# Reordering all engines' slots of a linear-attention and FFN layer, and moving the third layernorm's statistics from ScalarE to VectorE

### Which function is being tuned?

```python
# x: (16, 2048, 1024) fp32; per head h of 16, width 64
n = layernorm(x)
q, k, v = n @ Wq[h], n @ Wk[h], n @ Wv[h]
qf, kf = elu(q) + 1, elu(k) + 1
kv, z = kf.T @ v, kf.sum(rows)                 # over a whole sequence
ctx = (qf @ kv) / (qf @ z + 1e-6)
x = x + layernorm(concat(ctx) @ Wo)            # second layernorm
h = layernorm(x) @ weight @ aux1 @ aux2        # third layernorm
x = x + layernorm(tanh(h + bias))              # fourth layernorm
```

### What was edited?

The statistics of the third layernorm are now taken by VectorE right behind x1 (two bn_stats and a bn_aggr) in place of ScalarE's square with accumulation. Beside it the slots are rearranged: the second sequence's last key tiles move from s = 8..11 to s = 6..9, two query steps share slots s = 4 and 5, the second key-value product is spread over s = 13 to 15 with the ScalarE and VectorE copies interleaved, the scaling of query features is done in two halves in two slots, GpSimd's norm1 stands behind shift4 in stage B, the halves of the weight products are released one by one, the FFN product alternates between two PSUM tiles in the last ten tiles, and wk and the identity come in fp32 through the sync queue and are cast on VectorE.

```diff
 def k_tile(T):
-    return T - 4 if B0 + 8 <= T < B0 + 12 else None
+    return T - 2 if B0 + 6 <= T < B0 + 10 else None
...
+def scale_at(T):
+    s = T - B0
+    if T in (21, 22):
+        return 0, T - 21
+    return (s // 4 + 1, s % 4 - 2) if 0 <= s < 28 and s % 4 >= 2 else None
+
+def kv_at(T):
+    s = T - B0
+    if T < B0:
+        return 0, [2 * (T - 19), None, 2 * (T - 19) + 1] if 19 <= T < 23 else [None] * 3
+    return 1, {12: [None, None, 0], 13: [1, None, 2], 14: [3, None, 4], 15: [5, 6, 7]
+               }.get(s, [None] * 3)
...
 # gpsimd
             def norm3(g, before):
-                e.wait_ge(a_s3, g + 1)
-                small(rstd(2, r3_s[j][:], ss_s[j][:, 1:2], 1.0 / D))
+                e.wait_ge(v_s3, g + 1)
+                small(rstd(2, r3_s[j][:], ag3_s[j][:, 1:2], 1.0))
...
-                if k_tile(T + 1) is not None:
+                if T < B0 and k_tile(T + 1) is not None:
                     norm1(k_tile(T + 1))
...
                     shift4(s - 3)
+                if T >= B0 and k_tile(T + 1) is not None:
+                    norm1(k_tile(T + 1))
                 if b_tile(T) is not None:
                     norm3(s, lambda: mean4(s - 2) if s >= 2 else None)
...
 # vector
+            def stats3(g):
+                j = g % 2
+                e.wait_ge(v_x1, g + 1)
+                if g >= 2:
+                    e.wait_ge(g_xn2, g - 1)
+                e.bn_stats(bn3_s[j][:, 0:6], x1_b[g % 5][:, 0:512])
+                e.bn_stats(bn3_s[j][:, 6:12], x1_b[g % 5][:, 512:1024]).then_inc(v_b3, 1)
+                e.wait_ge(v_b3, g + 1)
+                e.bn_aggr(ag3_s[j][:], bn3_s[j][:]).then_inc(v_s3, 1)
...
                 if b_tile(T) is not None:
                     resid(s)
-                if T >= B0 and q_at(T) is not None:
-                    qf(q_at(T))
...
+                    stats3(s)
...
+                if q_at(T):
+                    qf(q_at(T)[0])
+                if scale_at(T) is not None:
+                    scale_q(*scale_at(T))
...
                 if b_tile(T - 3) is not None:
                     finish(s - 3)
...
-                b = den_at(T - 2)
-                if b is not None:
-                    scale_q(b)
...
 # scalar
-            def square3(g):
...
-                e.activation(junk(), x1_b[g % 5], AF.Square, bias=nm1_s[:, g:g + 1],
-                             accum_out=ss_s[j][:, 1:2]).then_inc(a_s3, 1)
```

More of the change, by code:

```diff
@@ L33, in k_tile @@
         return T
-    return T - 4 if B0 + 8 <= T < B0 + 12 else None
+    return T - 2 if B0 + 6 <= T < B0 + 10 else None
 def q_at(T):
+    s = T - B0
     if 11 <= T < 23:
-        return T - 11
-    return T - 16 if 28 <= T < 48 else None
+        return [T - 11]
+    if s in (4, 5):
+        return [2 * s + 4, 2 * s + 5]
+    return [s + 8] if 8 <= s < 24 else []
 def den_at(T):
@@ L48, in den_at @@
         return 0
-    if s == 13:
-        return 4
-    return s // 4 + 1 if s >= 0 and s % 4 == 0 and s <= 24 and s != 12 else None
+    return s // 4 + 1 if s % 4 == 0 and 0 <= s <= 24 else None
+def scale_at(T):
[4 more added lines that the diff above has]
+def kv_at(T):
+    s = T - B0
+    if T < B0:
+        return 0, [2 * (T - 19), None, 2 * (T - 19) + 1] if 19 <= T < 23 else [None] * 3
+    return 1, {12: [None, None, 0], 13: [1, None, 2], 14: [3, None, 4], 15: [5, 6, 7]
+               }.get(s, [None] * 3)
 def b_tile(T):
@@ L78, in build_nc @@
     wv_b = A("wv_b", [128, D], BF16)
+    eye_f = A("eye_f", [128, 128], F32)
     eye_b = A("eye_b", [128, 128], BF16)
@@ L105, in build_nc @@
     junk_b = A("junk_b", [128, D], BF16)
-    bias_b = xb_b[NSTAGE % 3]
+    bias_b = xb_b[(NSTAGE + 1) % 3]
     den_s = A("den_s", [16, 512], F32)
@@ L119, in build_nc @@
     ag_s = [A(f"ag_s{i}", [128, 2], F32) for i in range(2)]
+    bn3_s = [A(f"bn3_s{i}", [128, 12], F32) for i in range(2)]
+    ag3_s = [A(f"ag3_s{i}", [128, 2], F32) for i in range(2)]
     sw_s = [A(f"sw_s{i}", [128, 1], F32) for i in range(2)]
@@ L143, in ps_att, with ps_ffn @@
         return PS_G if g > NT and g % 2 else PS_A
+    def ps_ffn(g):
+        return PS_K if g >= NG - 10 and g % 2 else PS_H
     def ps_den(b):
@@ L162, in build_nc @@
         s_out = [sem(f"out_stored{i}") for i in range(5)]
-        s_w = {n: sem(f"loaded_{n}") for n in ("eye", "wk", "wq", "wv", "a1", "a2")}
+        s_w = {n: sem(f"loaded_{n}") for n in ("eye", "wq", "wv", "a1", "a2")}
         s_ta = [sem(f"xn_transposed{i}") for i in range(2)]
@@ L178, in build_nc @@
         v_const = sem("dve_const")
+        v_w = sem("dve_eye_wk")
         v_bn = sem("dve_bn")
@@ L189, in build_nc @@
         v_x1 = sem("dve_x1")
+        v_b3 = sem("dve_bn3")
+        v_s3 = sem("dve_stats3")
         v_y = sem("dve_y")
@@ L201, in build_nc @@
         a_s2 = sem("act_ss2")
-        a_s3 = sem("act_ss3")
         a_t = sem("act_tanh")
@@ L223, in xb_index @@
         def xb_index(g):
-            return NSTAGE + 1 + g
+            return NSTAGE + 2 + g
         def wait_xb(e, n):
@@ L234, in _, with load_first @@
         def _(e):
+            def load_first():
+                e.dma_start(out=eye_f[:], in_=eye_d).then_inc(s_w["eye"], 16)
+                e.dma_start(out=xb_b[0][:], in_=wk_d).then_inc(s_xb[0], 16)
             def stage(n):
@@ L237, in stage @@
                     e.wait_ge(g_w, n - 2)
-                src = wt_d if n < NCH else wo_d
-                e.dma_start(out=xb_b[n % 3][:], in_=src[rows(n % NCH), :]).then_inc(s_xb[n % 3], 16)
+                elif n == 2:
+                    e.wait_ge(v_w, 2)
+                src, i = wt_d if n < NCH else wo_d, n + 1
+                e.dma_start(out=xb_b[i % 3][:], in_=src[rows(n % NCH), :]).then_inc(s_xb[i % 3], 16)
             def load_bias():
@@ L243, in load_bias @@
                 e.dma_start(out=bias_b[:], in_=bias_d.broadcast_to([128, D])
-                            ).then_inc(s_xb[NSTAGE % 3], 16)
+                            ).then_inc(s_xb[(NSTAGE + 1) % 3], 16)
             def load_b(g):
@@ L248, in load_b @@
                 if g < 2:
-                    e.wait_ge(g_w, n - 2)
+                    e.wait_ge(g_w, NSTAGE - 1 + g)
                 elif g == 2:
-                    e.wait_ge(v_p, NCH)
+                    e.wait_ge(v_p, 2 * NCH)
                 else:
@@ L294, in store @@
                 e.dma_start(out=y_d[rows(g), :], in_=x1_b[g % 5]).then_inc(s_out[g % 5], 16)
+            load_first()
             for n in range(3):
@@ L369, in centre @@
                 settle()
-                wait_xb(e, n)
+                wait_xb(e, n + 1)
                 dst = big_wt if n < NCH else wo_b
-                e.tensor_scalar(chunk(dst, n % NCH, D), xb_b[n % 3][:], nw_s[j][:], 1.0,
+                e.tensor_scalar(chunk(dst, n % NCH, D), xb_b[(n + 1) % 3][:], nw_s[j][:], 1.0,
                                 ALU.add, ALU.mult).then_inc(g_w, 1)
@@ L424, in norm3 @@
                                 ALU.mult, ALU.add).then_inc(g_xn2, 1)
-            load("eye", eye_b[:], eye_d)
-            load("wk", wk_b[:], wk_d)
             e.memset(pw_s[:], -0.5).then_inc(g_const, 1)
@@ L473, in k_feat @@
                     e.wait_ge(s_ta[g % 2], 16 * (t // 2 + 1))
-                if g == 0:
-                    e.wait_ge(s_w["wk"], 16)
-                else:
+                if g:
                     e.wait_ge(*k_free[0])
@@ L523, in kv_piece @@
                 for h in range(2):
-                    if c:
+                    if n:
                         e.wait_ge((a_kv, v_kv)[h], n)
@@ L529, in q_half @@
             def q_half(i, h):
[L530 to L535, removed]
+                if i == 0 and h == 0:
+                    e.wait_ge(s_w["a1"], 16)
+                    e.wait_ge(g_w, NCH)
+                if i:
+                    e.wait_ge(v_q, 2 * i - 1 + h)
                 for k in range(NCH):
@@ L539, in q_half @@
                            chunk(big_wt, k, D)[:, h * 512:(h + 1) * 512], k == 0, k == NCH - 1)
-                if h:
-                    r.then_inc(p_qp, 1)
+                r.then_inc(p_qp, 1)
             def p_half(i, h):
[L544 to L549, removed]
+                if i == 0:
+                    e.wait_ge(s_w["a2"], 16)
+                    e.wait_ge(v_q, 2 * NCH)
+                else:
+                    e.wait_ge(v_p, 2 * i - 1 + h)
                 for k in range(NCH):
@@ L553, in p_half @@
                            chunk(a2_b, k, D)[:, h * 512:(h + 1) * 512], k == 0, k == NCH - 1)
-                if h:
-                    r.then_inc(p_pp, 1)
+                r.then_inc(p_pp, 1)
             def q_step(i):
@@ L601, in attend @@
                 r.then_inc(p_a, 1)
[L603 to L615, removed]
@@ L617, in _, with ffn_half @@
-            e.wait_ge(s_w["eye"], 16)
+            def ffn_half(g, h, b):
+                if h == 0:
+                    e.wait_ge(s_t2[g % 2], 16 * (g // 2 + 1))
+                    if g == 0:
```

(185 more changed lines are left out.)

### What did one profiled run look like?

The page is one execution under the profiler, slowest core; times in us unless marked ns, Lnnn a source line. Parts: engine busy times, 40 slices in busy tenths (PEclk is TensorE's granted clock), DMA queues, the critical chain, the costliest instruction groups (busy, mean ns, idle before and its releaser), DMA issues.

```text
span 545.8 us, 9413 instructions; the slowest of 8 cores (541.5 to 545.8 us)
## 1 busy us (share of the span) xinstructions
PE 403.7 (74%) x2624; PEld 190.3 (35%) x2624; DVE 268.7 (49%) x307; ACT 318.9 (58%) x462; POOL 312.4 (57%) x524
## 2 busy tenths in 40 slices
PE   0345797777748777888697799666987988978751
PEld 0344454433323333433243344322432433433320
DVE  2444567656766653544656555352644454343121
ACT  1666578854635353677567587834757665555541
POOL 4677675652422456656777766623676666665643
PEclk9999999998979997999898999967998998989977
DMA  8999984425453366847564745641474584774331
GB/s 213 217 257 251 262 251 154 154 61 162 121 108 86 92 195 140 221 147 193 136 212 102 211 117 176 142 130 19 104 248 119 154 216 154 152 239 116 114 99 77
DMA packets 80419, 86.24 MB, mean 158 GB/s; under 512 B 55280, under 2 KB 63472, under 8 KB 80368
## 3 DMA queue, kind: packets, MB, share of 16 engines
q1 hardware_dynamic: 73104, 63.85, 42.7%
q10 hardware_dynamic: 4608, 16.78, 9.2%
q0 software_dynamic: 2656, 5.01, 6.3%
HBM read 60.88 MB, written 16.91 MB: 143 GB/s over the span
## 4 chain that ended last, share of the span: by engine, by line
issue 23%; PE 21%; DVE 16%; ACT 13%; POOL 13%; DMA 11%; ACTq 1%; POOLq 1%; DVEq 1%; SPq 0%
PE PS_H L456 11%; DMA first<-x 6%; DVE big_aq L745 6%; POOL r_s L349 6%; PE PS_A L456 5%; POOL ve_s L347 4%; DMA wk_b<-wk 3%; ACT junk_b L895 3%; DVE kf_b L686 2%; PE PS_G L456 2%; PE PS_K L456 2%; ACT junk_b L886 2%; ACT junk_b L904 2%; ACT exq_b L845 2%; DMA rdbc_b<-rden_scratch 2%
## 5 line engine op out<-in xcount | busy, mean ns | idle before, releaser
L456 PE MATMUL PS_H<-big_wt,xn2t_b 128*128 128x512 bf16 x512 | 124.8, 399 | 18.2 <-ACT big_aq L878 10.4
L349 POOL TENSOR_TENSOR r_s<-ve_s,pw_s 128x1 f32<-128x1 f32 x128 | 75.3, 589 | 19.0 <-POOL ve_s L347 0.2
L745 DVE SCALAR_TENSOR_TENSOR big_aq<-PS_A,r_s,xb_b 128x1024 f32<-128x1024 f32 x24 | 30.8, 1284 | 110.6 <-POOL r_s L349 110.6
L347 POOL TENSOR_SCALAR ve_s<-ss_s 128x1 f32<-128x1 f32 x96 | 34.4, 358 | 84.9 <-ACT junk_b L904 54.3
L456 PEld LDWEIGHTS PS_H<-big_wt,xn2t_b 128*128 128x128 bf16 x512 | 50.8, 102 | 89.3 <-issue 39.3
L456 PE MATMUL PS_A<-big_a,qf_b 128*128 128x512 bf16 x256 | 62.2, 399 | 13.1 <-DVE big_aq L745 13.1
L904 ACT ACTIVATE junk_b<-big_aq,nm_s 128x1024 bf16<-128x1024 f32 x32 | 36.7, 1147 | 56.2 <-DVE big_aq L745 56.2
L347 POOL TENSOR_SCALAR ve_s<-ag_s 128x1 f32<-128x1 f32 x32 | 25.8, 808 | 72.0 <-DVE ag_s L679 71.5
L886 ACT ACTIVATE junk_b<-big_aq,nm_s 128x1024 bf16<-128x1024 f32 x32 | 36.8, 1149 | 38.6 <-POOL nm_s L380 38.6
L694 DVE SCALAR_TENSOR_TENSOR qf_b<-exq_b,qf_b 128x1024 bf16<-128x1024 bf16 x32 | 45.1, 1409 | 21.4 <-ACT exq_b L845 21.3
L834 ACT ACTIVATE kf_b<-PS_K 128x1024 bf16<-128x1024 f32 x32 | 32.6, 1020 | 35.2 <-PE PS_K L456 35.2
(11 more groups left out here) (92 smaller groups left out, 665.0 us busy)
## 6 DMA issues: line engine op xcount, KB each, us to landing
first<-x ACTq DMA_DIRECT2D x32, 512.0 KB, 5.7
xb_b<-x SPq DMA_DIRECT2D x32, 512.0 KB, 3.9
y<-big_aq SPq DMA_DIRECT2D x32, 512.0 KB, 2.9
rdbc_b<-rden_scratch SPq DMA_DIRECT2D x16, 512.0 KB, 7.5
xb_b<-wt SPq DMA_DIRECT2D x8, 512.0 KB, 10.8
xb_b<-wo SPq DMA_DIRECT2D x8, 512.0 KB, 7.8
big_a<-a POOLq DMA_DIRECT2D x1, 2048.0 KB, 40.1
big_aq<-a POOLq DMA_DIRECT2D x1, 2048.0 KB, 72.6
```

The lines of the kernel that those rows point to most:

```text
L347: small(e.tensor_scalar(ve, var, scale, float(EPS_LN), ALU.mult, ALU.add))
L349: return e.tensor_tensor(dst, ve, pw_s[:], ALU.pow)
L456: return e.matmul(out, lhsT, rhs, start=start, stop=stop, skip_group_check=True)
L745: e.scalar_tensor_tensor(x1_b[g % 5], ps_att(g)[:], r2_s[g % 2][:], xb_b[xb_index(g) % 3][:], ALU.mult, ALU.add).then_inc(v_x1, 1)
```

### What were the times without the change?

| | before |
| --- | --- |
| time, median of 3 | 547.66 us (547.51 to 547.73) |
| profiled execution | 547.61 us, span 545.8 us |
| TensorE busy | 403.7 us (74%) |
| ScalarE busy | 318.9 us (58%) |
| GpSimd (POOL) busy | 312.4 us (57%) |
| VectorE busy | 268.7 us (49%) |
| square with sum of the third layernorm (ScalarE, L904) | 32 of 1147 ns mean |
| bn_stats of the first layernorm (VectorE, L676), half a tile | 32 of 687 ns mean |

### What happened to the run time?

Run time went up by 2.1%.

The kernel became slower: 560.4 us (559.36 to 561.81) against 547.59 us; the ratio is 1.0211, 95% interval 1.0167 to 1.0255, so it is slower by 1.7 to 2.6%. The forecast was 527 us, so it missed the direction.

What follows compares the result with a forecast made beforehand. Stage B was taken to be bound by a ring through four engines, not a full one; 18 us lost against 43 won gave 25, a little held back for TensorE: 527 us, between 508 and 546.

Steps and rivals of the forecast that it cites:

- this mechanism: Ring in stage B: VectorE's statistics push finish and query features onto GpSimd's rstd; 0.7 to 0.8 us a slot, 18 us lost.
- the forecast's own 0.3 us for the statistics: Ring, VectorE: two bn_stats and an aggregate estimated to take 0.3 us more than ScalarE's square with its accumulator read.
- its price for a held step: Ring, GpSimd: a small step overlapping finish took 0.92 us before the change, undisturbed ones about 0.2.
- the gain of the rearrangement in stage B: Stage B: 11 us saved by spreading slot 15's copies, 12 by taking GpSimd's norm1 out of the ring in key slots.
- the forecast had held back some 4: Whole kernel: a little held back from the 25 us net gain because TensorE, at 74%, limits what shorter slots give.
- Stage A: Stage A: halves released singly and scaling moved from its DMA wait bring 17 us, the earlier wk about 3.
- The second key-value product spread over three slots: Slot 15, about 19 us above a plain slot: spread over three slots, its copies cost some 8, saving 11 us.
- The key slots: Eight key slots, about 3 us longer than the others: GpSimd's norm1 leaves the ring, 12 us saved.
- The named way to a slower end: VectorE's longer run holds each of GpSimd's three small ring steps, stage A stays load-bound: about 553 us; slower 0.12.

### Why was the prediction wrong?

The forecast was 527 us, 20 us faster; the kernel became 2.1% slower, 560.4 against 547.59 us.

**The main cause is the move of the third layernorm's statistics to VectorE: it costs about 27 us of the time.** With the statistics put back on ScalarE and everything else of the change kept, the kernel took 0.972 of the time before, so the rest of the change alone is a gain of 2.8%; with them it takes 1.021. Moved alone in the kernel before, they cost 6.5%, 35.5 us.

**How they cost it.** The kernel turns in a ring from one x1 (a tile's residual sum on VectorE) to the next: x1, statistics, GpSimd's rstd (one over the standard deviation) and mean of tanh, two squares on ScalarE, rstd, x1. With the statistics by bn_stats GpSimd's rstd starts only 0.33 us later than it did behind the square. But VectorE's `finish` (the sum that ends an earlier tile's fourth layernorm), which used to run while ScalarE squared, now queues behind the statistics and starts just when GpSimd takes up the rstd. GpSimd's first step on 128 single values then took 1.13 us in place of 0.19. Together that is 1.27 of the 1.28 us by which a plain late step grew, from 8.42 to 9.70 us. When `finish` was made to wait until the rstd and the mean were through, in the second half of stage B alone, that GpSimd step fell to 0.19 us, the ring to 8.94 us and the time by 2.0%.

The Trainium skill, page "SBUF — State Buffer", section "Who interferes with whom", says that a VectorE instruction with two SBUF inputs contends with a GpSimd instruction that reads SBUF, that the port pair they share is an exclusive lock, and that issue order decides who blocks. The traces agree: `finish` and the sum of the query features have two SBUF inputs; a GpSimd step issued behind them lasted 1.08 to 1.13 us, and `finish` issued behind GpSimd's xn2 (the 128x1024 step that writes the third layernorm's result) lasted 2.10 us in place of 1.28. x1, whose first input is in PSUM, ran beside a GpSimd step of 128x1024 that took 1.12 us, no longer than the 1.19 us of xn2 in the same slot with no VectorE instruction beside it.

**The forecast had this mechanism, and mis-sized it.** It put 0.7 to 0.8 us a slot over 24 slots, 18 us. Measured were 1.28 us in plain late steps and 1.35 us with a query tile, 27 us in all. The slip is that the later start and the hold were not added up: the forecast's own 0.3 us for the statistics plus a hold of nearly the whole `finish` gives the 1.3 us. And its price for a held step, 0.92 us in place of 0.2, was read where the GpSimd step began 0.40 us behind `finish`; after the change it began 0.21 us behind and lasted 1.13 us.

**The failed step is the gain of the rearrangement in stage B.** The forecast credited the rearrangement with 43 us; without the move of the statistics it gave about 15. Of the 33 us between the forecast and the measured time this is the larger part, 28 us; the statistics are 9 more, and the forecast had held back some 4. By parts:

- Stage A came out in size: 20 us expected, 20.6 won (first x1 at 176.5 us in place of 197.2). Its two causes, weight products released by halves and scaling moved off its DMA wait for 17 us, and an earlier wk for 3, were not tried apart. In the traces the first key features start 1.6 us earlier (19.45 us in place of 21.07), the slots with weight products between 84 and 109 us turn in 6.07 us in place of 7.30, and the wait of 3.38 us ahead of the scaling is gone, though VectorE now waits 4.4 us for the denominators one step earlier.
- The second key-value product spread over three slots was right: 11 us expected, 12.4 won in slot 15; with the statistics back on ScalarE, slots 12 to 15 together took 44.4 us in place of 57.0.
- The key slots were not: 12 us were expected from GpSimd taking the first layernorm of a key tile (norm1) only behind its work for `finish` (shift4), but tiles 0 to 15 took 176.4 us in place of 156.3, and still 172.1 with the statistics back on ScalarE (medians of the eight cores: 172.6, 156.9 and 166.1). How much each part of the rearrangement has in this stretch was not tried. The traces show two places. In slots 4 and 5, which now take two query steps each, the steps from tile 4 to 6 took 24.3 us on the median core with the statistics on either engine, and 19.8 before the change. And on the slowest core the step from tile 6 to 7 took 16.51 us, because VectorE stood 7.38 us at the first half of the scaling, waiting for the broadcast denominators from DRAM, with the finish, the key features and the next tile's statistics behind it; on the other seven cores this step took 11.7 to 14.5 us, and 12.5 before (VectorE, kernel after):

```profile
255.58 2.13 DVE L770 TENSOR_TENSOR qf_b<-qf_b,rdbc_b 128x1024 bf16<-128x1024 bf16 x2 [7.38 <-DMA rdbc_b<-rden_scratch]
257.63 1.27 DVE L796 SCALAR_TENSOR_TENSOR big_aq<-big_aq,r_s 128x1024 f32<-128x1024 f32 x1
```

- A cost was overlooked. Four tiles form a group, whose query features are scaled together. In two halves the second half falls into the slot just ahead of the group that needs it, behind x1 and its statistics. The group's first attention product then starts late: TensorE idled 6.50 us before it, and the step took 13.44 us where plain ones take 9.70. With the scaling whole in the third slot of a group these steps fell to 9.7 to 10.5 us in the second half of stage B, and the time by 2.3%, 12.7 us. The prediction saw in this scaling only the wait that it leaves in stage A.

The named way to a slower end, about 553 us by holds of 2 us on GpSimd in nearly every slot with stage A unchanged, had the right cause. That its time came near is partly luck: a plain slot lost 1.28 us and not 2, and stage A did win its 20 us, while the loss in the key slots and by the split scaling stood in no forecast.

### What carries over to other kernels?

Moving work to an idle engine moves what queues behind it too: ask what that engine's next instruction will now run beside, and whether the two share a path to memory. Here a GpSimd step on 128 values that stands on the ring was held for 0.94 us, and with a start 0.33 us later every plain late turn grew by 1.28 us, whatever the shares of busy time say. And work split in order to fill gaps must still be complete before its first reader: look where the last half lands, not the first.

### What did the runs show of the hardware that was not expected?

A GpSimd instruction on 128 single values, 0.19 us by itself, took as long as the VectorE instruction with two SBUF inputs that started 0.2 us ahead of it: 1.13 us beside 1.29 us. With the order of starts turned round (GpSimd's step 0.15 us ahead) it took 0.19 us, and the next one 1.50 us.

TensorE paid for the gap twice. Behind the idle 6.50 us ahead of a group's first product its granted clock from 495 to 500 us was 0.50, the 1.2 GHz level, and the product took 6.20 us in place of the 3.62 us that it takes at the 2.4 GHz level, 2.6 us more (two stretches of the kernel after; the columns are start and end, length, busy time of the engines, granted clock, DMA share and GB/s):

```profile
495.00:500.00 5.00, 4.87 (x12) 1.75 (x13) 1.07 (x1) 1.24 (x2) 3.12 (x6) 0.50 0.49 149
505.00:515.00 10.00, 10.00 (x49) 4.52 (x47) 4.32 (x6) 4.47 (x8) 6.47 (x12) 1.00 0.43 132
```
